# Table entries as single bytes, sixteen registers loaded per step, in a graph network kernel

## What was changed

Each step's tables hold one byte per entry, in rows of sixteen, and one load puts a row into sixteen registers. There is a table per stage, in which the entries for the gather and for the add that follows it stand in one row, though they belong to different steps. A tile is read from its register directly; a place is worked out from the tile and its bank, by two multiplications and an addition. The tables are assembled from three byte arrays by eight transfers in the keys stage. Cut to its core:

```diff
-WORDS = 4
-TILE_BITS = 5
-PLACE_BITS = 12
+ROW = 16
+AHEAD = 2
+BACK = 3
...
-                for n in range(2):
-                    sp.dma_start(s.tabs[n][:, :], row_of(d.tabs[n][0:UNITS * WORDS])).then_inc(s_tab, 16)
+                unit = lambda dram, width, used: dram.rearrange("(a c w) -> a c w", a=1, w=width)[:, 0:UNITS, 0:used]
+                rows = lambda table, back, lo, hi: table[:, :].rearrange("a (c w) -> a c w", w=ROW)[:, back:back + UNITS, lo:hi]
+                sp.wait_ge(s_blank, 1)
+                for table, back in ((s.tab_sum, AHEAD), (s.tab_soft, AHEAD + BACK), (s.tab_rel, 0)):
+                    sp.dma_start(rows(table, 0, 0, 8), unit(d.unit_s, 8, 8)).then_inc(s_tab, 16)
+                    sp.dma_start(rows(table, back, 8, 16), unit(d.unit_d, 8, 8)).then_inc(s_tab, 16)
+                sp.dma_start(rows(s.tab_gate, AHEAD + BACK, 0, 12), unit(d.unit_p, 12, 12)).then_inc(s_tab, 16)
+                sp.dma_start(rows(s.tab_gate, 0, 12, 16), unit(d.unit_d, 8, 4)).then_inc(s_tab, 16)
...
-def load_unit(s, pe, table, unit, slot):
-    pe.reg_load(s.unit_regs[slot * WORDS:(slot + 1) * WORDS], table[0:1, bass.ds(unit * WORDS, WORDS)])
-def unit_word(s, pe, slot, word):
-    return pe.snap(s.unit_regs[slot * WORDS + word], min_val=0, max_val=(1 << 30) - 1)
-def field(nc, value, n, bits, most):
-    if n:
-        value = value // (1 << n * bits)
-    return nc.s_assert_within(value % (1 << bits), 0, most, ...)
...
+def load_row(s, pe, table, row, slot=0):
+    pe.reg_load(s.unit_regs[slot * ROW:(slot + 1) * ROW], table[0:1, bass.ds(row * ROW, ROW)])
+def tile_at(s, pe, n):
+    return pe.snap(s.unit_regs[n], min_val=0, max_val=TILES - 1)
+def place_at(nc, s, pe, n, bank):
+    place = tile_at(s, pe, n) * PITCH + pe.snap(s.unit_regs[bank], min_val=0, max_val=BANKS - 1) * (512 - PER_BANK * PITCH)
+    return nc.s_assert_within(place, 0, PLACE_MAX, ...)
... neighbour sums, gather and add
-                    load_unit(s, pe, s.tabs[0], i * 6 + (ahead * 6 + u), u)
-                    tiles = src_tiles(nc, s, pe, u)
+                    load_row(s, pe, s.tab_sum, i * 6 + (ahead * 6 + u))
...
-                                             s.xp[:, bass.ds(tiles[c * Q + q], 1), :], start=q == 0, stop=q == Q - 1)
+                                             s.xp[:, bass.ds(tile_at(s, pe, c * Q + q), 1), :], start=q == 0, stop=q == Q - 1)
...
-                    places = dst_places(nc, s, pe, u)
-                        place = places[c]
+                        place = place_at(nc, s, pe, 8 + c, 8 + UN + c)
... weighted sums, gather and add
-                    load_unit(s, pe, table, unit, u)
-                    tiles = dst_tiles(nc, s, pe, u) if gated else src_tiles(nc, s, pe, u)
+                    load_row(s, pe, table, unit)
...
-                            place = places[c * Q + q] if gated else places[c]
+                            place = place_at(nc, s, pe, c * Q + q, UN * Q + c * Q + q) if gated else place_at(nc, s, pe, 8 + c, 8 + UN + c)
... relation stage
-                        load_unit(s, pe, s.tabs[0], unit + n, h * 2 + n)
-                    near = [tile for n in range(2) for tile in src_tiles(nc, s, pe, h * 2 + n)]
-                    own = [tile for n in range(2) for tile in dst_tiles(nc, s, pe, h * 2 + n)]
+                        load_row(s, pe, s.tab_rel, unit + n, n)
```

More of the change, by code:

```diff
@@ L12 @@
 I32 = mybir.dt.int32
+U8 = mybir.dt.uint8
 N = 3125
@@ L362, in count_phase @@
         d_f = sb("d_f", [P, UC * UN * Q])
-        bank_i = sb("bank_i", [P, UC * UN * Q], I32)
-        bank_f = sb("bank_f", [P, UC * UN * Q])
+        d_bank = sb("d_bank", [P, UC * UN * Q], I32)
+        s_bank = sb("s_bank", [P, UC * UN * Q], I32)
         s_f = sb("s_f", [P, UC * UN * Q])
[L366 to L369, removed]
+        scaled = sb("scaled", [P, UC * UN * Q])
+        unit_s = sb("unit_s", [P, UC, 8], U8)
+        unit_d = sb("unit_d", [P, UC, 8], U8)
+        unit_p = sb("unit_p", [P, UC, 2 * UN * Q], U8)
         d_lin = sb("d_lin", [P, UC * UN], I32)
@@ L391, in _ @@
                 sp.wait_ge(s_tabs, 1)
-                for n in range(2):
-                    sp.dma_start(d.tabs[n].rearrange("(p w) -> p w", p=P), tab[n][:, :, :].rearrange("p c w -> p (c w)")).then_inc(s_out, 16)
+                for dram, tile in ((d.unit_s, unit_s), (d.unit_d, unit_d), (d.unit_p, unit_p)):
+                    sp.dma_start(dram.rearrange("(p w) -> p w", p=P), tile[:, :, :].rearrange("p c w -> p (c w)")).then_inc(s_out, 16)
                 sp.dma_start(d.chunk_d.rearrange("(p w) -> p w", p=P), d_lin[:, :]).then_inc(s_out, 16)
-                sp.wait_ge(s_out, 48)
+                sp.wait_ge(s_out, 64)
             @block.tensor
@@ L417, in _ @@
                 dve.memset(blank[:, :], 0.0)
+                dve.memset(unit_s[:, :, :], 0)
+                dve.memset(unit_d[:, :, :], 0)
                 steps.done(dve.tensor_copy(iota_t[:, :], s.iota[:, 0:TILES]))
@@ L446, in _ @@
                 steps.done(dve.tensor_scalar(blk[:, :], blk[:, :], 1.0, None, ALU.subtract))
-                steps.done(dve.tensor_scalar(off_f[:, :], blk[:, :], 41.0, None, ALU.mult))
-                steps.done(dve.tensor_copy(blk_i[:, :], off_f[:, :]))
+                steps.done(dve.tensor_scalar(scaled[:, :], blk[:, :], 41.0, None, ALU.mult))
+                steps.done(dve.tensor_copy(blk_i[:, :], scaled[:, :]))
                 steps.done(dve.tensor_scalar(d_i[:, :], blk_i[:, :], 10, None, ALU.logical_shift_right))
@@ L452, in _ @@
                 steps.done(dve.scalar_tensor_tensor(s_f[:, :], d_f[:, :], -float(TILES), blk[:, :], ALU.mult, ALU.add))
[L453 to L460, removed]
@@ L461, in _ @@
-                per_chunk = lambda t: t[:, :].rearrange("p (c n q) -> p c n q", n=UN, q=Q)[:, :, :, 0]
[L462 to L477, removed]
@@ L478, in _ @@
-                for n in range(2):
-                    pack(tab[n][:, :, UN], tiles, TILE_BITS)
+                per_chunk = lambda t: t[:, :].rearrange("p (c n q) -> p c n q", n=UN, q=Q)[:, :, :, 0]
+                for value, bank in ((d_f, d_bank), (s_f, s_bank)):
+                    steps.done(dve.tensor_scalar(scaled[:, :], value[:, :], 13.0, None, ALU.mult))
+                    steps.done(dve.tensor_copy(bank[:, :], scaled[:, :]))
+                    steps.done(dve.tensor_scalar(bank[:, :], bank[:, :], 6, None, ALU.logical_shift_right))
@@ L480, in _ @@
+                dve.tensor_copy(unit_s[:, :, 0:UN * Q], blocks(s_f))
+                dve.tensor_copy(unit_d[:, :, 0:UN], per_chunk(d_f))
+                dve.tensor_copy(unit_d[:, :, UN:2 * UN], per_chunk(d_bank))
+                dve.tensor_copy(unit_p[:, :, 0:UN * Q], blocks(s_f))
+                dve.tensor_copy(unit_p[:, :, UN * Q:], blocks(s_bank))
                 dve.tensor_copy(d_lin[:, :].rearrange("p (c n) -> p c n", n=UN), per_chunk(d_f)).then_inc(s_tabs, 1)
@@ L759, in keys_phase @@
         s_in = [sem(f"in{g}") for g in range(SEGS)]
-        s_turn, s_lanes, s_weight, s_tab = (sem(n) for n in ("turn", "lanes", "weight", "tab"))
+        s_turn, s_lanes, s_weight, s_tab, s_blank = (sem(n) for n in ("turn", "lanes", "weight", "tab", "blank"))
         s_out = [sem(f"out{r}") for r in range(RING)]
@@ L777, in _ @@
                     sp.wait_ge(s_out[r], 48 * (SEGS // RING))
-                sp.wait_ge(s_tab, 32)
+                sp.wait_ge(s_tab, 128)
             @block.scalar
@@ L799, in _ @@
                     last.then_inc(s_turn, 1)
+            @block.vector
+            def _(dve):
+                for table in (s.tab_sum, s.tab_gate, s.tab_soft, s.tab_rel):
+                    last = dve.memset(table[:, :], 0)
+                last.then_inc(s_blank, 1)
 def open_sums(pe, s, acc):
@@ L820, in add_sums @@
     return last
-def load_unit(s, pe, table, unit, slot):
-    pe.reg_load(s.unit_regs[slot * WORDS:(slot + 1) * WORDS], table[0:1, bass.ds(unit * WORDS, WORDS)])
-def unit_word(s, pe, slot, word):
-    return pe.snap(s.unit_regs[slot * WORDS + word], min_val=0, max_val=(1 << 30) - 1)
-def field(nc, value, n, bits, most):
-    if n:
-        value = value // (1 << n * bits)
[L836 to L856, removed]
+def load_row(s, pe, table, row, slot=0):
[4 more added lines that the diff above has]
+    place = tile_at(s, pe, n) * PITCH + pe.snap(s.unit_regs[bank], min_val=0, max_val=BANKS - 1) * (512 - PER_BANK * PITCH)
+    return nc.s_assert_within(place, 0, PLACE_MAX, skip_runtime_bounds_check_because="the bank is that of the tile")
 def chunked(row):
@@ L923, in turn @@
                     for u in range(6):
-                        if not (final and u > 3):
+                        if final and u > 3:
+                            load_row(s, pe, s.tab_sum, i * 6 + (u + 2))
+                        else:
                             gather(i, (u + 2) // 6, (u + 2) % 6)
@@ L992, in weighted_sums @@
```

(27 more changed lines are left out.)

## The computation

```
sage, twice:  agg = segment_sum(x[src], dst);  x @ W_self + (agg / deg) @ W_neigh + b
relation:     msg = h2[src, rel_type] * norm;  agg = segment_sum(msg, dst)
gated:        msg = gate(edge) * h[dst] * (cw * mj);  agg = segment_sum(msg, src)
softmax:      ex = exp(e - seg_max[dst]);  a = ex / segment_sum(ex, dst)[dst]
              rst = segment_sum(soft_label[src] * a, dst)
```

## Baseline

| | before |
|---|---|
| time, median of 2 (us) | 8187.58 (8180.31 to 8194.84) |
| profiled execution (us) | 8173.43, span 8171.7 |
| PE busy | 5826.3 us (71%) |
| PEld busy | 3517.6 us (43%) |
| DVE busy | 3918.6 us (48%) |
| ACT busy | 2078.9 us (25%) |
| POOL busy | 2597.1 us (32%) |
| granted TensorE clock, whole run | 0.526 |

### Profiler output for the unedited kernel

The page is one execution under the profiler, slowest core; times in us unless marked ns, Lnnn a source line. Parts: engine busy times, 40 slices in busy tenths (PEclk is TensorE's granted clock), DMA queues, the critical chain, the costliest instruction groups (busy, mean ns, idle before and its releaser), DMA issues. The chain is left out here.

```text
span 8171.7 us, 149163 instructions
## 1 busy us (share of the span) xinstructions
PE 5826.3 (71%) x31049; PEld 3517.6 (43%) x31055; DVE 3918.6 (48%) x13832; ACT 2078.9 (25%) x6254; POOL 2597.1 (32%) x3473
## 2 busy tenths in 40 slices
PE   1777772777776777776777777655777777677777
PEld 1555441444444444444555555433444444344443
DVE  6544441222222222221777777655555555655555
ACT  0222220111111111111444444432222222222222
POOL 0777771000000000000777777642222222222222
PEclk9655665555555555555555555555555555555555
DMA  7111118111110111100665555793111111000100
GB/s 181 40 39 38 39 37 47 33 32 33 32 33 25 33 32 33 32 32 28 149 147 146 145 146 145 124 103 62 51 50 47 51 50 47 29 32 32 33 32 28
DMA packets 709968, 500.09 MB, mean 61 GB/s; under 512 B 435165, under 2 KB 620966, under 8 KB 709800
## 3 DMA queue, kind: packets, MB, share of 16 engines
q1 hardware_dynamic: 579428, 444.43, 20.4%
q0 software_dynamic: 62464, 51.45, 5.5%
q10 hardware_dynamic: 68036, 3.70, 0.9%
HBM read 407.85 MB, written 91.05 MB: 61 GB/s over the span
## 5 line engine op out<-in xcount | busy, mean ns | idle before, releaser
L1441 POOL DMA_INDIRECT rels_rows<-table_r,rels_stage x1134 | 1135.3, 1001 | 3172.2 <-ACT rels_stage L1491 2862.5
L904 PE MATMUL sum_rows<-xp,sum_hot_t 128*128 x4536 | 1029.2, 304 | 502.1 <-issue 496.4
L964 DVE TENSOR_SCALAR sum_hot_d<-iota_b,edge 128x128 bf16<-128x128 bf16 x2268 | 392.8, 249 | 1590.6 <-PE sum_acc L918 1590.6
L1039 PE MATMUL sum_acc<-sum_msg,sum_hot_e 128*128 128x98 bf16 x3402 | 885.9, 260 | 46.3 <-issue 14.9
L904 PEld LDWEIGHTS sum_rows<-xp,sum_hot_t 128*128 128x128 bf16 x4536 | 473.4, 104 | 996.8 <-issue 593.5
L945 ACT CAST sum_msg<-sum_rows 128x441 bf16<-128x441 f32 x756 | 400.8, 530 | 1899.0 <-PE sum_rows L904 1899.0
L744 POOL DMA_INDIRECT sorted<-sort_edge,sort_at x816 | 783.1, 960 | 279.5 <-issue 249.3
L1468 PE MATMUL rels_acc<-rels_scaled,rels_hot_d 128*128 128x48 f32 x2268 | 527.5, 416 | 423.7 <-ACT rels_scaled L1503 421.5
L1041 PE MATMUL sum_acc<-sum_msg,sum_hot_e 128*128 128x49 bf16 x3402 | 749.5, 220 | 0.0
L1026 PE MATMUL sum_rows<-xp,sum_hot_t 128*128 x2268 | 516.4, 304 | 256.9 <-DVE sum_full L1159 153.3
L1468 PEld LDWEIGHTS rels_acc<-rels_scaled,rels_hot_d 128*128 128x128 f32 x2268 | 498.1, 330 | 453.1 <-issue 453.1
(11 more groups left out here) (343 smaller groups left out, 8378.3 us busy)
## 6 DMA issues: line engine op xcount, KB each, us to landing
sum_keys<-lane_row SPq DMA_DIRECT2D x504, 288.0 KB
rels_weights<-weight_row SPq DMA_DIRECT2D x189, 384.0 KB
rels_keys_s<-lane_row SPq DMA_DIRECT2D x189, 192.0 KB
rels_keys_d<-lane_row SPq DMA_DIRECT2D x189, 192.0 KB
sorted<-sentinel SPq DMA_DIRECT2D x9, 3528.0 KB, 28.9
gates<-rels_gate_out SPq DMA_DIRECT2D x189, 147.0 KB, 2.1
sum_full<-gates SPq DMA_DIRECT2D x378, 73.5 KB
rels_gate<-sorted SPq DMA_DIRECT2D x189, 144.0 KB
```

Of the source, the lines that this page charges most:

```text
L904: last = pe.matmul(rows[b][:, c * WIDE:(c + 1) * WIDE], hot_t[h][q][:, b * UN + c, :], s.xp[:, bass.ds(tiles[c * Q + q], 1), :], start=q = ...
L964: last = dve.tensor_scalar(hot_d[h][:, c, :], s.iota_b[:, :], s.edge[:, bass.ds(i * TURN + (h * HALF + c), 1), LANE_D], None, ALU.is_equal)
L1039: pe.matmul(acc[:, bass.ds(place, PITCH)], hot_e[h][q][:, b * UN + c, :], msg[u][:, c, 0:PITCH], start=False, stop=False, skip_group_check ...
L1441: pool.indirect_dma_start(rows[h][:, u, :], None, d.table_r, bass.IndirectOffsetOnAxis(ap=stage[h][:, u:u + 1], axis=0)).then_inc(s_rows[h ...
```

## Forecast, written ahead of the run

The prediction took TensorE's instruction queue to set the pace of the sums. Savings of 400 us (270, 80 and 50) less 90 us for larger loads gave 8188 - 310 = 7878 us, range 7700 to 8500 us.

## Measured

Change in run time: +71.9%.

The changed kernel takes 14071.65 us (14071.06 to 14072.24) against 8187.58 us: 1.7187 times the time before, with an interval of 1.7113 to 1.726. Its profiled execution has a span of 14070.4 us.

A forecast was written before the change was run, and what follows sets the result against it.

The forecast's parts named there:

- 60 ns more for a load of sixteen registers: Every step of the sums: a sixteen-register load costs 60 ns more in 1512 steps, 90 us, an estimate.
- The rival: Sums: a load is paid by the register, 1.0 us more in each of 1512 steps, near 9290 us; slower: chance 0.31.
- out of reach: Relation stage: TensorE waits 421 us there for ScalarE, so no saving arrives.
- The saving in the gathers: Gather matmuls: without divisions and remainders, register work falls from 127 to 65 ns; six matmuls save about 0.36 us per step.
- the 270 us forecast: Two neighbour sums: the cheaper gather register work saves 270 us over 756 steps.
- 80 were forecast: Last (softmax) sum, 378 steps: 80 of 136 us saved, as its gathers already wait 153 us for VectorE.
- the places of the adds: Adds: places lose a remainder and gain two multiplies and an add, for no change in time.
- a gain of 50 us was forecast: Gated sum, three gather matmuls per step: some 70 us saved, of which 50 arrive.
- The tables' transfers: Keys stage: the tables' small transfers hide under it, so no time was counted for them.

## Afterwards

### Why the prediction was wrong

The prediction was 7878 us, with a range of 7700 to 8500 us; the time is 14071.65 us.

**The main cause is the register load.** A register load is paid by the register, and a byte entry costs 3.6 times a word: sixteen bytes take 3787 ns where four packed words took 331 ns, in a queue that works in order and that sets the pace of the sums. With the per-step loads taken out of both kernels, so that the steps share entries loaded ahead of their stage, the changed one takes 7079.72 us and the one before 7325.65 us. So the loads cost the changed kernel 14071.65 - 7079.72 = 6992 us, and the kernel before, which took 8178.63 us beside these runs, 853 us. The difference is 6139 us; the rest of the change saves 246 us of it, and 5893 us of loss remain.

**The step that failed** is the term "60 ns more for a load of sixteen registers", 90 us in all over the 1512 steps of the sums. It measured 3787 - 331 = 3456 ns more, and the relation stage's 378 loads, which the sum left out, pay it as well. It was an estimate with nothing under it, as the trace before held loads of four words only, and it took the price for that of a load and not of a register.

**The rival named the mechanism, but not its size.** The prediction's way to a slower kernel was a load paid by the register, at the 83 ns that 331/4 gives, for 9290 us. The count was right: with the neighbour sums' table of the changed kernel held as 32-bit words, a load of sixteen registers took 1105 ns, 3.3 times the load of four. The form of the entry was left out: with the rows loaded four bytes at a time, four bytes took 989 ns, and the kernel 14786.22 us. The prediction priced sixteen words, and the change loads sixteen bytes. Its range also ended at 8500 us, below its own rival at 9290 us, though it gave a slower kernel a chance of 0.31.

The Trainium skill, page "Runtime: NRT & Kernel Launch", section "Instruction fetch mechanics", gives about 200 ns a register for register loads from HBM, "even for bulk". The tables here lie in on-chip memory; the runs agree that the pay is by the register, and measure 64 ns for a word and 233 ns for a byte.

**The relation stage was counted as out of reach, and lost 933 us.** The argument was that TensorE waits 421 us there for ScalarE, so that less register work brings nothing. That holds for a saving in the arithmetic: with the loads out of the loops the stage takes 1652 us with either arithmetic. It doesn't hold for a cost: two loads of 3.8 us stand in the same queue between an add and the next gather, and each of the 189 gathers idles 6.4 us for issue (1202.4 us in all). In its queue ScalarE copies the gathered rows before it scales the rows of the next add, and now waits 1669.8 us in all for the gathers, against 558.6 before; so the adds come later too.

**The saving in the gathers was right in kind.** The register work of a gather matmul was put at 65 ns after dropping division and remainder; it measures 53 to 59 ns, against a median of 127 ns before, and the gather of six matmuls takes 0.97 us against 1.35 us. With the loads out of both kernels the neighbour sums save 188 us of the 270 us forecast, the softmax sum 93 us where 80 were forecast.

**The places were not neutral.** The prediction put the places of the adds at no change. A place from tile and bank, by two multiplications and an addition, makes blocks of 175 to 181 ns, where division and remainder from a packed word made 75 to 133 ns. This is the likely reason that the neighbour sums fall short, and that the gated sum, which has six places a step and only three gather matmuls, is 17 us slower with the loads out of both kernels, where a gain of 50 us was forecast. It was not tried alone, and which of the operations in the block is dear wasn't separated.

**The tables' transfers were not quite hidden.** The prediction hid them under the stage that writes the keys. The first gather starts 12 us later than before, 1385.3 against 1373.1 us. SyncE's queue issues the eight transfers from 1342.1 to 1362.8 us, where two took it from 1340.2 to 1352.9, and the writes of the keys stand behind them in that queue.

### What to carry to other kernels

Count registers and their type before putting a load into an engine's queue: four packed words that are taken apart by division cost 331 ns for the load and some 70 ns more of arithmetic per gather matmul than entries that need no division, and the same entries as sixteen bytes cost 3787 ns for the load. A price that the trace shows at one size only (here four words) is a guess at another size and another type; when the sum hangs on it, the range has to hold the case in which the whole price scales. A stage that waits for another engine absorbs a saving in its queue, but not a delay that stands in order between its two halves.

### What was not expected of the hardware

- A register load has hardly a fixed part: 4, 8 and 16 words take 331, 592 and 1105 ns, and the line through them leaves some 70 ns for none; for bytes, 989, 1920 and 3787 ns, it is some 55 ns.
- A byte costs 233 ns a register and a word 64 ns, though sixteen bytes are no more data than four words. Why isn't shown: byte entries that all start on a word's boundary were not tried.
- A load delays the queue by more than its duration. Taking the loads out of the changed kernel shortened its 1512 sum steps by 5966 us, 3.95 us each, while the load and its address take 3.83 us; in the kernel before it was 799 us, 0.53 us a step, against 0.38 us. The queue's records show most of the rest: in both kernels a median of 58 ns lies between the record before the load and the load, and 58 ns again between the load and the record behind it. With the address that is 42 + 58 + 3787 + 58 = 3945 ns, and 52 + 58 + 331 + 58 = 499 ns before.
- The kernel before was limited by these loads as well: with its loads taken out of the loops it takes 7325.65 us, 10% less.
